# Attention scores as float32 matmuls of the loaded rows, with a mirrored corner, and the small constants on another queue

**Trace summary.** One profiled execution on the slowest core, in us unless ns is written; L12 is line 12 of the kernel. 1 busy time (PEld: TensorE's weight loads), 2 busy tenths in 40 slices (PEclk: granted clock), 3 DMA queues, 4 the chain that ended last, 5 costly groups with the idle time before them and its releaser, 6 DMA issues.

```text
span 480.3 us, 8062 instructions; the slowest of 8 cores (473.8 to 480.3 us)
## 1 busy us (share of the span) xinstructions
PE 451.5 (94%) x3066; PEld 407.1 (85%) x3066; DVE 329.2 (69%) x717; ACT 205.4 (43%) x409; POOL 124.3 (26%) x198
## 2 busy tenths in 40 slices
PE   8897999899999999999999999999999989799963
PEld 7885888788888898888889899999899878589953
DVE  2688899954557655655764576777648677968995
ACT  3425554544345332423633234644334645654440
POOL 3030000052501300050121005130414327672532
PEclk9897999999999999999999999999979989899996
DMA  6654232010000000000000000000003300000001
GB/s 155 198 131 160 75 118 73 30 44 1 0 1 1 1 12 12 1 0 2 1 0 4 20 1 1 1 0 3 1 0 132 130 3 2 0 2 2 0 1 44
DMA packets 8710, 16.40 MB, mean 34 GB/s; under 512 B 1760, under 2 KB 2784, under 8 KB 8544
## 3 DMA queue, kind: packets, MB, share of 16 engines
q1 hardware_dynamic: 8672, 15.89, 10.6%
HBM read 15.36 MB, written 0.52 MB: 33 GB/s over the span
## 4 chain that ended last, share of the span: by engine, by line
PE 78%; DVE 13%; issue 3%; ACT 3%; DMA 1%; SPq 1%; POOL 0%; DVEq 0%; POOLq 0%; ACTq 0%
PE bank L70 23%; PE bank L71 22%; PE bank L72 22%; PE bank L2004 2%; DVE beats L1582 1%; PE bank L2085 1%; PE bank L2105 1%; DVE dab L1608 1%; DMA xall<-in_x 1%; DVE wf L1214 1%; PE bank L2166 1%; PE bank L2160 1%; PE bank L2109 1%; PE bank L1976 1%; DVE w_l L1192 1%
## 5 line engine op out<-in xcount | busy, mean ns | idle before, releaser
L70 PE MATMUL bank<-at_l,w_h 128*128 128x512 f32 (+1 forms) x320 | 113.5, 355 | 2.1 <-ACT hb L861 2.1
L71 PE MATMUL bank<-at_h,w_l 128*128 128x512 f32 (+1 forms) x320 | 113.1, 353 | 0.0
L72 PE MATMUL bank<-at_h,w_h 128*128 128x512 f32 (+1 forms) x320 | 112.6, 352 | 0.0
L1366 DVE TENSOR_TENSOR hb<-hb,bank 128x512 f32<-128x512 f32 (+1 forms) x80 | 46.3, 579 | 67.2 <-PE bank L72 51.4
L861 ACT ACTIVATE hb<-bank 128x512 f32<-128x512 f32 (+1 forms) x80 | 40.9, 511 | 100.8 <-PE bank L72 100.7
L803 ACT ACTIVATE hh<-hb 128x512 fp32r<-128x512 f32 (+1 forms) x80 | 43.7, 546 | 86.6 <-DVE hb L1366 86.5
L70 PE MATMUL bank<-w_l,hh 128*128 128x256 f32 x256 | 75.8, 296 | 3.0 <-DVE hl L1192 3.0
L72 PE MATMUL bank<-w_h,hh 128*128 128x256 f32 x256 | 73.0, 285 | 0.0
L71 PE MATMUL bank<-w_h,hl 128*128 128x256 f32 x256 | 73.0, 285 | 0.0
L70 PEld LDWEIGHTS bank<-at_l,w_h 128*128 128x128 f32 x320 | 62.0, 194 | 9.1 <-ACT hb L861 2.5
L72 PEld LDWEIGHTS bank<-at_h,w_h 128*128 128x128 f32 x320 | 62.1, 194 | 8.1
(11 more groups left out here) (259 smaller groups left out, 932.7 us busy)
## 6 DMA issues: line engine op xcount, KB each, us to landing
wq<-in_codes SPq DMA_DIRECT2D x12, 256.0 KB, 2.6
sc<-in_scales SPq DMA_DIRECT2D x12, 256.0 KB, 2.9
w_raw<-in_w_mlp SPq DMA_DIRECT2D x6, 512.0 KB, 4.6
xall<-in_x SPq DMA_DIRECT2D x8, 256.0 KB, 5.9
xt_raw<-in_xt SPq DMA_DIRECT2D x3, 512.0 KB, 8.2
win_raw<-in_w_in SPq DMA_DIRECT2D x1, 1156.0 KB, 8.9
wo_raw<-in_w_out SPq DMA_DIRECT2D x1, 512.0 KB, 9.8
xt_raw<-in_xt SPq DMA_DIRECT2D x2, 256.0 KB, 2.7
```

Of the source, the lines that this page charges most:

```text
L70: pe.matmul(out, w_hi, m_lo, start=start, stop=False, **kw)
L71: pe.matmul(out, w_lo, m_hi, start=False, stop=False, **kw)
L72: return pe.matmul(out, w_hi, m_hi, start=False, stop=stop, **kw)
L1366: dve.tensor_tensor(hb[:, n % 2, 0:TOK[c]], hb[:, n % 2, 0:TOK[c]], up_ps(c, n), ALU.mult).then_inc(s_h, 1)
```

**Starting point.**

- median of 3 runs: 482.55 us (480.44 to 483.58)
- time of the profiled execution: 481.99 us
- its span on the slowest core (core 0): 480.3 us
- spans of the eight cores: 473.8 to 480.3 us
- TensorE matmul busy: 451.5 us (94%)
- VectorE, ScalarE, GpSimd busy: 329.2, 205.4, 124.3 us
- first matmul of the feed-forward: at 35.04 us

**Computes.**

```python
def _L0_attn_ref(x):                       # x: 2 x 2048 x 256
    scores = jnp.einsum('bci,bcj->bij', x, x)     # 256 x 256 for each sequence
    weights = jax.nn.softmax(scores, axis=-1)
    context = jnp.einsum('bij,bcj->bci', weights, x)
    return context
...
x = L0_attn_x
x = _layernorm(x + _L0_attn_ref(x), axis=-1)
x = _layernorm(x + _L0_ffn_ref(x, ...), axis=-1)
x = _layernorm(x + _L1_attn_ref(x, ...), axis=-1)
x = _layernorm(x + _L1_ffn_ref(x, ...), axis=-1)
```

**Patch.** The scores no longer pass through a high and a low part: TensorE multiplies the loaded float32 rows, 256 columns for the upper rows and 128 for the lower ones. The missing 128 x 128 corner is copied from PSUM by ScalarE, transposed by TensorE and written beside its block; the two maxima are separate instructions, and the two rows of blocks lie in two PSUM banks. The seven small constants go out from ScalarE's queue instead of SyncE's, ahead of ScalarE's other work. Four placements differ: the high part of weight block 2 comes after the first gelu, GpSimd negates the decay rate after the halo terms, VectorE takes the low part of the next x before the scale of block 11, and the exponential of the decay rate is not between the quarters any more.

```diff
+        def score_ps(i):
+            return bank[2 * i][:, 0:H]
...
             load_x(0)
             load_x(1)
-            for dst, src in ((cw[:], conv_w), (cb[:], conv_b), (nw[:], norm_w), (dtb[:], dt_bias.broadcast_to([P, HEADS])),
-                             (a4[:], a_log.broadcast_to([P, HEADS])), (d4[:], d_skip.broadcast_to([P, HEADS])),
-                             (keep4[:], keep_in.broadcast_to([P, QUARTERS]))):
-                sp.dma_start(dst, src).then_inc(c_small, 16)
             load_x(2)
             load_x(3)
...
-            pool.wait_ge(c_a4, 1)
-            pool.tensor_tensor(na4[:], wide_i[:, 0:HEADS], a4[:], ALU.subtract).then_inc(c_na4, 1)
             pool.wait_ge(c_wch, 2)
             pool.wait_ge(c_init, 2)
             halo_terms(0)
+            pool.wait_ge(c_a4, 1)
+            pool.tensor_tensor(na4[:], wide_i[:, 0:HEADS], a4[:], ALU.subtract).then_inc(c_na4, 1)
...
-            def xs_hi(f, half):
-                tiles = slice(2 * half, 2 * half + 2)
-                act.wait_ge(s_x[2 * f + half], 16)
-                if f > 1:
-                    act.wait_ge(s_xs_free, f - 1)
-                copy(xs[:, f % 2, tiles, 0:H], xall[:, f, tiles]).then_inc(s_xs_hi, 1)
+            def score_corner():
+
+                act.wait_ge(s_nmax, 1)
+                copy(soft[:, 1, 0:P], score_ps(0)[:, P:H]).then_inc(s_corner, 1)
 
             def score_exp():
-                act.wait_ge(s_nmax, 1)
                 for i in range(2):
-                    act.activation(soft[:, i], bank[0][:, i * H:(i + 1) * H], ACT.Exp, bias=nmax[:, i:i + 1],
+                    act.wait_ge(s_nmax, i + 1)
+                    act.activation(soft[:, i], score_ps(i), ACT.Exp, bias=nmax[:, i:i + 1],
                                    accum_out=rsum[:, i:i + 1]).then_inc(s_exp, 1)
...
-            for f in range(QUARTERS):
-                if f == 2:
-                    act.wait_ge(c_small, 16 * 7)
-                    act.activation(a4[:], a4[:], ACT.Exp).then_inc(c_a4, 1)
-                for half in range(2):
-                    xs_hi(f, half)
+            for dst, src in ((cw[:], conv_w), (cb[:], conv_b), (nw[:], norm_w), (dtb[:], dt_bias.broadcast_to([P, HEADS])),
+                             (a4[:], a_log.broadcast_to([P, HEADS])), (d4[:], d_skip.broadcast_to([P, HEADS])),
+                             (keep4[:], keep_in.broadcast_to([P, QUARTERS]))):
+                act.dma_start(dst, src).then_inc(c_small, 16)
+            act.wait_ge(c_small, 16 * 7)
+            act.activation(a4[:], a4[:], ACT.Exp).then_inc(c_a4, 1)
             weights_hi(0)
+            score_corner()
             score_exp()
             xt_hi(0)
             softmax_hi()
             weights_hi(1)
             for k in range(KT):
                 at_hi(0, k)
-            weights_hi(2)
 
             for c in range(CHUNKS):
                 p, q = c - 1, c - 2
                 for n in range(NB0):
                     gelu(c, n)
+                    if c == 0 and n == 0:
+                        weights_hi(2)
...
                 if n == 11:
+                    xt_lo(1)
                     dequant_scale(11)
-                    xt_lo(1)
...
             def score_max():
                 dve.wait_ge(s_sc_mm, 1)
-                dve.tensor_reduce(nmax[:], bank[0][:].rearrange("p (i c) -> p i c", i=2), AX_X, ALU.max,
-                                  negate=True).then_inc(s_nmax, 1)
+                for i in range(2):
+                    if i == 1:
+                        dve.wait_ge(s_mirror, 1)
+                    dve.tensor_reduce(nmax[:, i:i + 1], score_ps(i), AX_X, ALU.max,
+                                      negate=True).then_inc(s_nmax, 1)
...
-            for f in range(QUARTERS):
-                for half in range(2):
-                    xs_low(f, half)
             dequant_shift(0)
...
             def scores(f):
-                u = f % 2
+
+
                 for t in range(NT):
                     if t % 2 == 0:
-                        pe.wait_ge(s_xs_lo, 2 * f + t // 2 + 1)
+                        pe.wait_ge(s_x[2 * f + t // 2], 16)
                     for i in range(2):
-                        mm = exact3(pe, bank[0][:, i * H:(i + 1) * H], xs[:, u, t, i * P:i * P + P],
-                                    xs[:, u, t, H + i * P:H + i * P + P], xs[:, u, t, 0:H], xs[:, u, t, H:2 * H],
-                                    start=f == 0 and t == 0 and i == 0, stop=f == QUARTERS - 1 and t == NT - 1,
-                                    skip_group_check=True)
-                mm.then_inc(s_xs_free, 1)
+                        mm = pe.matmul(score_ps(i)[:, i * P:H], xall[:, f, t, i * P:(i + 1) * P],
+                                       xall[:, f, t, i * P:H], start=f == 0 and t == 0,
+                                       stop=f == QUARTERS - 1 and t == NT - 1, skip_group_check=True)
                 if f == QUARTERS - 1:
-                    pe.wait_ge(s_xs_free, f + 1)
-                    pe.sem_inc(s_sc_mm, 1)
+                    mm.then_inc(s_sc_mm, 1)
+
+            def mirror_scores():
+                pe.wait_ge(s_const, 13)
+                pe.wait_ge(s_corner, 1)
+                pe.transpose(score_ps(1)[:, 0:P], soft[:, 1, 0:P], ident).then_inc(s_mirror, 1)
...
             for f in range(QUARTERS):
                 scores(f)
+            mirror_scores()
             keep_clock(50)
             softmax_transpose()
```

More of the change, by code:

```diff
@@ L298, in build @@
             w0_l.append(sb(f"w0_l{i}", [P, JPR, 2, 512], F32R))
-        xall, xs = over(region_at[2], ("xall", [P, QUARTERS, NT, H], F32), ("xs", [P, 2, NT, 2 * H], F32R))
+        xall, = over(region_at[2], ("xall", [P, QUARTERS, NT, H], F32))
         zs, ee, au_h, au_l, cs, gg = over(
@@ L319, in build @@
         s_w = [sem(f"codes_loaded{i}") for i in range(2)]
-        s_xs_free = sem("xs_free")
-        s_xs_hi = sem("xs_hi_ready")
-        s_xs_lo = sem("xs_lo_ready")
         s_warm = sem("filler_operand_ready")
         s_sc_mm = sem("scores_done")
+        s_corner = sem("score_corner_copied")
+        s_mirror = sem("score_corner_mirrored")
         s_nmax = sem("score_max_ready")
@@ L807, in weights_hi @@
                 if j == JOBS // 2:
-                    act.wait_ge(s_xs_free, QUARTERS)
+                    act.wait_ge(s_sc_mm, 1)
                 for nib in range(2):
@@ L1222, in weights_low @@
                 if j == JOBS // 2:
-                    dve.wait_ge(s_xs_free, QUARTERS)
+                    dve.wait_ge(s_sc_mm, 1)
                 for nib in nibs:
```

**Predicted.** Up to 21.24 us the kernel was taken as bound by the arrival of x, then one chain to the first feed-forward matmul. Gains 4.9 - 0.6 + 1.3 = 5.6 us gave 477.0 us, range 472.5 to 481.0.

**After the run.** The kernel now needs 2.7% more time.

The changed kernel takes 494.91 us (median of 4 executions, 493.36 to 496.55), the kernel before 481.90 us beside it (480.44 to 483.58): 1.027 times as long, with an interval of 1.023 to 1.031.

What follows compares the result with a forecast made beforehand.

Steps and rivals of the forecast that it cites:

- strongest rival: Scores: float32 pieces do not overlap, 96 pieces take 27 us, scores end near 31 us, kernel about 491 us; no separate chance.
- the prediction's main sum: Scores on TensorE: 16 float32 tiles of three column blocks take 11.5 to 13.5 us, against about 11.6 us for 96 reduced matmuls.
- the end of the scores near 16.3 us: Score stage: x issued 3.3 us earlier, no high and low part (1.4 us); all that follows moves, gaining 4.9 us.
- The small terms: Beside the scores' gain: the mirror costs 0.6 us, the first gelu gains 1.3 us; other placements counted as nothing.
- The mirror: After the scores: shorter first maximum, corner copy, transpose and second maximum cost 0.6 us of the gain.
- The gain at the first gelu: First gelu: with the high part of weight block 2 copied after it, 1.3 us of TensorE's 2.07 us wait is gained.

**Why the prediction was wrong.**

**The main cause: a lower granted clock for TensorE.** The forecast was 477.0 us, a gain of 5.6 us; the time is 494.91 us. The reduced score products became float32 products that stream nearly without a pause beside the loads, and some 4.5 us into them (between 9 and 10 us) pairs of cores are granted 0.81 instead of 1.00, until 168 to 169 us. In the profiled execution four cores had it and took 490.1 us in the median; the other four kept their clock and took 474.9 us. That the low clock makes the time is shown by these cores side by side; that the float32 products make it more frequent rests on counts. An execution is called low here when a core's mean clock over it is below 0.95. With the score products alone put back to reduced matmuls, all else of the change kept, one chip showed no low execution in ten (480.24 us; the kernel before had 6 of 19 there), and another one in ten, where the changed kernel had five in ten and the kernel before 2 in 23. With the float32 products alone put into the kernel before, all cores were low in all four executions (496.59 us), on a chip where the kernel before is low in all of seven as well.

The prediction had no term for this: it took the clock of the kernel before for granted in every stage after the scores, without a reason, and that put a term of some 15 us at nothing. Its strongest rival, that the float32 pieces would not overlap, the scores would take 27 us and the kernel about 491 us, comes near the measured time by luck, through another mechanism: the 32 products took 11.33 us on core 0, near the 11.5 to 13.5 us of the prediction's main sum. The Trainium skill, in "FP8 and Floating Point Precision" under "TensorE Precision Notes", counts four passes for true float32; 6,144 columns of four passes at 2.4 GHz are an estimate of 10.2 us, and the trace is near it.

The outcome is one of odds, not of a fixed price. The kernel before has low executions too, 6 of 19, 7 of 7 and 2 of 23 in three later sets, each on a chip of its own, with medians of 492.9 to 494.9 us. In the comparison that gave 494.91 us the kernel before had none in four by its times and the changed kernel four of four. Without low cores the changed kernel is at 0.997 of before (0.9945 to 1.0002) on the one chip where it was seen both ways: medians of 479.90 against 480.86 us.

**The place of the products bears on the odds, by small counts their type does too, and float32 is not needed.** Held until the first loads had landed, the same float32 products left every core at its clock in four of five executions, on the chip where everything else was low, the kernel before with its reduced products included. Reduced matmuls in the early place, four for each float32 one, were low in one of eight on a chip where the float32 ones were low in five of ten; by these counts alone chance would do as much about once in eight. Not settled is what about the place matters: beside the loads, right behind the filler matmuls, or at the same moment on all cores; the held products also started up to 4.5 us apart on the cores, some of them at the lower of TensorE's two levels. Nor is it settled whether it is the type or the unrounded operands.

The Trainium skill, in "TensorE: Matmul & The Clock Gate", Part 1, tells of a peak-current limit that takes a die to 13/16 of the full clock and depends on the data. The trace agrees in the level (0.81) and differs in its extent: pairs of cores were taken, not the die, and they were back at 1.00 after 168 to 169 us with TensorE fully busy. That current is the cause was not measured here, and no run changed the data alone.

**The gain that was forecast did not come either.** The step "I put the end of the scores near 16.3 us, which gains 4.9 us" was right in its first half (16.50 us on core 0) and wrong in its second. The maximum does not follow the scores, it follows VectorE's queue, in which the expansion of weight block 0 stands ahead of it. It starts 3.6 us after the codes and scales have landed on every one of the eight cores, and they land from 13.92 to 18.11 us. On the mean of the cores it starts at 19.16 us instead of 19.90 us: 0.75 us instead of 4.9. The 4.9 us were also counted from core 0, whose maximum was the latest of the eight before (21.24 us). On four cores it already came behind VectorE's queue without a wait, as here on core 2 of the kernel before:

```profile
19.11 0.68 DVE L1301 TENSOR_REDUCE nmax<-bank 128x2 f32<-128x512 f32 x1
```

Even the 0.75 us were lost on the way to the feed-forward, which the prediction had moving along with the maximum. From the first maximum to the first feed-forward matmul every core took 13.8 us before; after the change the cores took 14.56 to 17.07 us, and that matmul starts at 34.86 us on the mean instead of 33.70 us. The longest, 16.1 to 17.1 us, are cores 1, 4 and 7: the codes landed there last (15.89, 18.11 and 17.27 us), TensorE had stood meanwhile and was at the lower of its two levels for a while (0.53 on core 4 from 24 to 26 us). In the one execution without a low core that was profiled the matmul starts at 35.80 us on the mean, and such executions still take as long as before; so the end of the kernel does not simply move with the scores, and what made up for the late start was taken apart no further than the next paragraph does.

**The small terms were about right on core 0.** The mirror (corner copy, transpose and second maximum) was put at 0.6 us: from the start of the first maximum to the end of the exponentials core 0 took 2.23 us, before 1.75 us, so 0.5 us. The gain at the first gelu, from copying the high part of weight block 2 after it, was put at 1.3 us: from the first feed-forward matmul to the first down-projection the time fell from 9.41 to 7.87 us on core 0, 1.5 us, although the wait for the gelu (2.07 us) came back in part as a wait for VectorE's low part of the hidden rows (2.15 us, 0.67 us before).

**What to carry to other kernels.**

Before a product is moved to another type or packed closer, look at the granted clock of all cores behind it: here the clock fell within a stage of 11 us and stayed low for some 160 us. When a kernel shows several outcomes by chance, count them beside the control on the same chip; one comparison of four executions against four gave 2.7%, and in a later set half of the changed kernel's executions had that and the others were level with before. And an operand that comes earlier is worth only what the consumer's own queue lets through: look at what stands ahead of it there and what that waits for.

**What the runs showed of the hardware.**

- Pairs of neighbouring cores (2 and 3, 6 and 7) went to a granted clock of 0.81 between 9 and 10 us, on both dies, and came back to 1.00 between 168 and 169 us, with TensorE fully busy around the return (8.00 of the 8 us from 160 us on, core 7). In no run was one core of a pair low without the other.
- The chips differ much in how often this falls on one and the same kernel: 2 of 23 executions of the kernel before, 6 of 19, 7 of 7.
- At 0.81 a 512-column matmul starts every 0.26 us instead of every 0.23 us.
